# Low halves of the node features: which engine makes them, and when

**Profile.** How to read it: one execution, slowest core, us unless ns; L and a number is a source line. 1 busy time by engine, 2 the same in 40 slices (tenths; PEclk the granted TensorE clock), 3 DMA queues, 4 the chain that set the end, 5 groups by cost and what they waited for, 6 DMA issues and landing times.

```text
span 1794.1 us, 29875 instructions
## 1 busy us (share of the span) xinstructions
PE 1606.6 (90%) x9608; PEld 914.6 (51%) x9609; DVE 1158.1 (65%) x2322; ACT 835.2 (47%) x1118; POOL 721.4 (40%) x614
## 2 busy tenths in 40 slices
PE   0789999998399999899999989999998999999987
PEld 0344444443246666554566655556666554665653
DVE  7788787785554665855565585645557664555665
ACT  2211111212455765644655565455657444556553
POOL 4001111112354544825444473544447434445552
PEclk9999999999599999999999999999999999999999
DMA  5000000000527866701777780057779203688631
GB/s 179 24 1 0 0 0 0 0 0 0 171 56 133 162 131 122 158 7 30 128 136 140 125 183 28 3 113 137 140 130 181 67 1 77 127 156 144 117 93 57
DMA packets 450851, 154.99 MB, mean 86 GB/s; under 512 B 423312, under 2 KB 434314, under 8 KB 450710
## 3 DMA queue, kind: packets, MB, share of 16 engines
q1 hardware_dynamic: 449746, 151.76, 42.0%
q10 hardware_dynamic: 964, 1.51, 0.3%
HBM read 43.18 MB, written 5.18 MB: 27 GB/s over the span
## 4 chain that ended last, share of the span: by engine, by line
PE 49%; DMA 6%; issue 5%; ACT 5%; DVE 4%; POOL 3%; SPq 2%; POOLq 0%; DVEq 0%; ACTq 0%
PE ps L1528 6%; DMA pT<-p 5%; PE ps L64 5%; PE ps L65 4%; PE ps L66 4%; PE psB L1508 4%; PE psA L1508 4%; PE psA L64 3%; PE psA L65 3%; PE psA L66 3%; PE psB L64 2%; PE psB L66 2%; PE psB L65 2%; PE ps L1542 2%; POOL p L1018 2%
## 5 line engine op out<-in xcount | busy, mean ns | idle before, releaser
L1018 POOL TENSOR_TENSOR p<-pr,p 128x1280 f16<-128x1280 f32 x160 | 422.5, 2643 | 444.8 <-ACT p L1144 419.5
L393 DVE TENSOR_SCALAR oh_src<-iota,ids 128x1250 f16<-128x1250 f16 x352 | 191.1, 543 | 69.4 <-PE p_cnt L573 32.6
L573 PE MATMUL p_cnt<-oh_src,oh_dst 128*128 128x512 f16 (+1 forms) x1056 | 210.0, 344 | 27.1 <-DVE oh_dst L395 27.1
L1144 ACT ACTIVATE p<-pr 128x1280 f16<-128x1280 f32 x160 | 203.2, 1270 | 15.7 <-DMA pT<-p 1.8
L1528 PE MATMUL ps<-pT,v 128*128 128x256 f16 (+3 forms) x1600 | 184.3, 270 | 13.7 <-DMA pT<-p 13.5
L1337 DVE SCALAR_TENSOR_TENSOR x<-ps,small,x 128x512 f32<-128x512 f32 (+1 forms) x160 | 119.8, 748 | 99.5 <-PE ps L66 98.5
L1528 PEld LDWEIGHTS ps<-pT,v 128*128 128x128 f16 (+1 forms) x1600 | 154.9, 98 | 49.4 <-issue 22.8
L573 PEld LDWEIGHTS p_cnt<-oh_src,oh_dst 128*128 128x128 f16 x1056 | 88.6, 98 | 145.7 <-DVE oh_dst L395 83.5
L1137 ACT ACTIVATE pr<-psB,small 128x1250 f32<-128x1250 f32 (+1 forms) x80 | 103.9, 1299 | 120.9 <-DVE small L1302 120.9
L1137 ACT ACTIVATE pr<-psA,small 128x1250 f32<-128x1250 f32 x80 | 103.3, 1291 | 104.4 <-DVE small L1302 104.4
L1302 DVE CUSTOM_DVE_ANT_0 psA<-psA,edges 128x1250 f32<-128x1250 f32 x80 | 116.8, 1460 | 45.2 <-PE psA L1508 44.8
(11 more groups left out here) (264 smaller groups left out, 3414.4 us busy)
## 6 DMA issues: line engine op xcount, KB each, us to landing
wstage<-in_m_w SPq DMA_DIRECT2D x16, 512.0 KB
pT<-p SPq DMA_TRANSPOSE x320, 3.6
wstage<-in_w_cond SPq DMA_DIRECT2D x8, 512.0 KB
pT<-in_wv SPq DMA_DIRECT2D x32, 128.0 KB, 3.2
pT<-in_wo SPq DMA_DIRECT2D x32, 128.0 KB, 2.9
wstage<-in_wq SPq DMA_DIRECT2D x6, 512.0 KB
wstage<-in_wk SPq DMA_DIRECT2D x6, 512.0 KB
x_scratch<-x SPq DMA_DIRECT2D x1, 2560.0 KB, 9.0
```

The source lines that it names most:

```text
L393: dve.tensor_scalar(oh_src[:, slot, :], iota[:], ids[:, 0, bass.ds(i * SLOTS + slot, 1)], None, ALU.is_equal)
L573: last = pe.matmul(p_cnt[:, a:b], oh_dst[:, slot, :], oh_src[:, slot, a:b], start=False, stop=False)
L1018: pool.tensor_tensor(p16[:, n % 2, 1, :], pr[:, n % 2, :], p16[:, n % 2, 0, :], ALU.subtract).then_inc(p16_lo, 1)
L1144: act.activation(p16[:, n % 2, 0, :], pr[:, n % 2, :], ACT.Copy).then_inc(p16_hi, 1)
```

**Old kernel.**

| what | before |
|---|---|
| median of 3 runs (lowest to highest) | 1795.57 us (1794.03 to 1796.16) |
| the profiled execution: its own time / span of its instructions | 1795.91 / 1794.1 us |
| granted TensorE clock, mean | 0.984 |
| busy over the span: PE, DVE, ACT, POOL | 90%, 65%, 47%, 40% |
| busy in 0 to 54.40 us: PE, DVE, ACT, POOL | 11.32, 34.45, 12.57, 21.94 us |
| busy in 54.40 to 86.40 us: PE, DVE, ACT, POOL | 26.75, 29.74, 10.20, 0.00 us |
| ids land; VectorE converts them | 9.79 us |
| seven angle operations on VectorE (lines 349 to 356) | 12.00 to 19.39 us |
| TensorE's products of the id spans (line 545), 2.72 us | from 20.46 us |
| the range chain's first copy (line 365), 0.99 us | 23.29 us |
| two more operations of the range chain on 10x316 (lines 366 and 367) | 0.37 and 0.54 us |
| ranges known (line 386 begins) | 48.33 us |
| the first segment's 24 counting matmuls, eight one-hot pairs (line 573) | 5.22 us from 55.21 us |
| load of the neighbour weights, from issue to landing | 5.0 us |
| conditioning and the cleared padding (line 468 begins) | 86.26 us |

**Computes.**

```python
# x (1250, 512); src, dst (40000,), sorted by dst; node_vec1 (1250, 1)
agg = segment_sum(x[src], dst, n)
cnt = segment_sum(ones, dst, n)
agg = agg / maximum(cnt, 1.0)[:, None]
h = x @ w_self.T + agg @ w_neigh.T + bias
x = layernorm(x + relu(layernorm(h) * gamma + beta))
...
ph = node_vec1 * freqs                      # 32 frequencies
emb = concatenate([sin(ph), cos(ph)], axis=-1)
cond = silu(emb @ f_w1 + f_b1) @ f_w2 + f_b2
for i in range(4):                          # conditioned norms, edge attention, MLP
    ...
x = layernorm(x + blocks(x, cond, src, dst))
```

**Change tried.** The rests `xT_lo` and `x_lo` are subtracted on VectorE between segments of the first tile instead of on GpSimd ahead of it. The low half of the self weights moves from before the last segment to behind it. The first four angle operations on VectorE stand ahead of the ids' conversion, the other three behind the copies of the turned ids. The first conditioning product (`f1`) on TensorE stands behind the first segment. The loads of x and its transpose are queued ahead of the conditioning weights, and the noise ahead of three constants; `const` has a semaphore of its own.

```diff
@@ -195,15 +195,15 @@
                     sp.dma_start(ids_raw[full:full + 1, i, NG - 1, rest:P],
                                  ids_in[E - (P - rest):E].rearrange("(c e) -> c e", c=1)).then_inc(ld_ids, 16)
+            sp.dma_start(stage[:].rearrange("p (k n) -> p k n", k=KD),
+                         io["xT"].rearrange("(k p) n -> p k n", p=P)).then_inc(ld_xT, 16)
+            sp.dma_start(x[:, 0:NT - 1, :], io["x"][0:(NT - 1) * P, :].rearrange("(t p) d -> p t d", p=P)).then_inc(ld_x, 16)
+            sp.dma_start(x[0:TAIL, NT - 1, :], io["x"][(NT - 1) * P:N, :]).then_inc(ld_x, 16)
             sp.dma_start(f1[:], io["f_w1"]).then_inc(ld_f, 16)
             sp.dma_start(fb1[:], io["f_b1"].rearrange("(p a) -> p a", a=1)).then_inc(ld_f, 16)
             for q in range(4):
                 sp.dma_start(f2[:, 32 * q:32 * q + CE], io["f_w2"]).then_inc(ld_f, 16)
                 sp.dma_start(fb2[32 * q:32 * q + CE, :], io["f_b2"].rearrange("(p a) -> p a", a=1)).then_inc(ld_f, 16)
-            sp.dma_start(stage[:].rearrange("p (k n) -> p k n", k=KD),
-                         io["xT"].rearrange("(k p) n -> p k n", p=P)).then_inc(ld_xT, 16)
-            sp.dma_start(x[:, 0:NT - 1, :], io["x"][0:(NT - 1) * P, :].rearrange("(t p) d -> p t d", p=P)).then_inc(ld_x, 16)
-            sp.dma_start(x[0:TAIL, NT - 1, :], io["x"][(NT - 1) * P:N, :]).then_inc(ld_x, 16)
             for i, w in enumerate((io["w_self_T"], io["w_neigh_T"])):
                 sp.wait_ge(stage_free, i + 1)
                 sp.dma_start(stage[:, 0:KD * D].rearrange("p (k d) -> p k d", k=KD),
@@ -224,12 +224,6 @@
             pool.memset(mhalf[:], -0.5).then_inc(gp, 1)
-            pool.wait_ge(ac, 1)
-            pool.tensor_tensor(xT_lo[:, :, 0:N], stage[:].rearrange("p (k n) -> p k n", k=KD), xT_hi[:, :, 0:N],
-                               ALU.subtract).then_inc(stage_free, 1)
-            pool.wait_ge(ac, 2)
-            pool.tensor_tensor(x_lo[:], x[:], x_hi[:], ALU.subtract).then_inc(split_done, 1)
-
             pool.wait_ge(gp, 1)
             pool.wait_ge(ld_vec, 48)
             for t in range(NT):
@@ -251,12 +245,12 @@
         @block.scalar
         def _(act):
-            act.dma_start(const[:], io["const"]).then_inc(ld_const, 16)
+            act.dma_start(const[:], io["const"]).then_inc(ld_first, 16)
+            act.wait_ge(padded, 2)
+            act.dma_start(noise[:, 0:N], io["noise"].partition_broadcast(2 * FREQ)).then_inc(ld_noise, 16)
             act.dma_start(ident[:], io["ident"]).then_inc(ld_const, 16)
             act.dma_start(iota[:], io["iota"].partition_broadcast(P)).then_inc(ld_const, 16)
             act.dma_start(quad_no[:], io["quad_no"].partition_broadcast(NT)).then_inc(ld_const, 16)
-            act.wait_ge(padded, 2)
-            act.dma_start(noise[:, 0:N], io["noise"].partition_broadcast(2 * FREQ)).then_inc(ld_noise, 16)
             for i, v in enumerate((io["bias"], io["gamma"], io["beta"])):
                 act.dma_start(vecs[:, i, :], v.partition_broadcast(P)).then_inc(ld_vec, 16)
@@ -333,6 +327,13 @@
                 dve.wait_ge(dv, chain[0])
+            nf = 2 * FREQ
+            dve.wait_ge(ld_noise, 16)
+            dve.wait_ge(ld_first, 16)
+            link(dve.tensor_scalar(turns[:], noise[:], const[0:nf, C_FREQ:C_FREQ + 1], None, ALU.mult))
+            link(dve.tensor_scalar(noise[:], turns[:], MAGIC, MAGIC, ALU.add, ALU.subtract))
+            link(dve.tensor_tensor(turns[:], turns[:], noise[:], ALU.subtract))
+            link(dve.tensor_scalar(turns[:], turns[:], const[0:nf, C_PHASE:C_PHASE + 1], None, ALU.add))
             dve.wait_ge(ld_ids, 16 * 7)
             dve.tensor_copy(ids_row[:], ids_raw[:]).then_inc(rows_ready, 1)
             dve.wait_ge(rows_ready, 1)
@@ -342,24 +343,16 @@
                 for g in range(NG):
                     last = dve.tensor_copy(span10[:, i, g, :], span[:, i, g:g + 1].to_broadcast([P, NT]))
             last.then_inc(span_ready, 1)
-            dve.wait_ge(ld_const, 64)
-
-            nf = 2 * FREQ
-            dve.wait_ge(ld_noise, 16)
-            link(dve.tensor_scalar(turns[:], noise[:], const[0:nf, C_FREQ:C_FREQ + 1], None, ALU.mult))
-            link(dve.tensor_scalar(noise[:], turns[:], MAGIC, MAGIC, ALU.add, ALU.subtract))
-            link(dve.tensor_tensor(turns[:], turns[:], noise[:], ALU.subtract))
-            link(dve.tensor_scalar(turns[:], turns[:], const[0:nf, C_PHASE:C_PHASE + 1], None, ALU.add))
+            for i in range(2):
+                dve.wait_ge(ids_T, i + 1)
+                last = dve.tensor_copy(ids[:, i, :], bank[i][:, 0:NG * P])
+                last.then_inc(ids_ready, 1)
             link(dve.tensor_scalar(noise[:], turns[:], MAGIC, MAGIC, ALU.add, ALU.subtract))
             link(dve.tensor_tensor(turns[:], turns[:], noise[:], ALU.subtract))
             half = 0.49999994
             dve.tensor_scalar(turns[:], turns[:], half, -half, ALU.min, ALU.max).then_inc(angle_ready, 1)
-            for i in range(2):
-                dve.wait_ge(ids_T, i + 1)
-                last = dve.tensor_copy(ids[:, i, :], bank[i][:, 0:NG * P])
-                last.then_inc(ids_ready, 1)
-
-            dve.wait_ge(ld_const, 64)
+
+            dve.wait_ge(ld_const, 48)
             dve.wait_ge(span_T, 2)
             for i in range(2):
                 link(dve.tensor_copy(spanT[:, i, :], bank[i][0:NT, 0:NQUAD * SLOTS]))
@@ -455,6 +448,16 @@
                 dve.wait_ge(e_ready, 3)
                 dve.tensor_tensor(turns[0:CE, :], turns[0:CE, :], noise[0:CE, :], ALU.mult).then_inc(silu_ready, 1)
+            def features_low():
+
+                dve.wait_ge(ac, 1)
+                dve.tensor_tensor(xT_lo[:, :, 0:N], stage[:].rearrange("p (k n) -> p k n", k=KD), xT_hi[:, :, 0:N],
+                                  ALU.subtract).then_inc(stage_free, 1)
+
+            def rows_low():
+                dve.wait_ge(ac, 2)
+                dve.tensor_tensor(x_lo[:], x[:], x_hi[:], ALU.subtract).then_inc(split_done, 1)
+
             def weights_low(i):
                 dve.wait_ge(ac, 3 + i)
                 dve.scalar_tensor_tensor(w_lo[:, i], stage[:, 0:KD * D].rearrange("p (k d) -> p k d", k=KD), WS,
@@ -485,10 +488,11 @@
                     before = dve.value_load(ranges[0:1, 4, bass.ds(t, 1)], min_val=0, max_val=NQUAD * NT)
                     bounds = segments_of(nc, dve, first_quad, size, end, NQUAD)
                     count = in_register(dve, t + 2)
-                    dve.wait_ge(ld_const, 64)
+                    dve.wait_ge(ld_const, 48)
                     dve.wait_ge(ids_ready, count)
                     segment(bounds, before, 0)
                 if first:
+                    features_low()
                     silu_input()
                 if mid:
                     counts_split(t - 1)
@@ -503,11 +507,12 @@
                 if counts:
                     segment(bounds, before, 2)
                 if first:
-                    weights_low(0)
+                    rows_low()
                 if counts:
                     segment(bounds, before, 3)
                     next_ids(bounds, before)
                 if first:
+                    weights_low(0)
                     conditioning()
                 if isinstance(t, int) and t == 1:
                     conditioning_halves()
@@ -531,7 +536,8 @@
         @block.tensor
         def _(pe):
             pe.wait_ge(rows_ready, 1)
-            pe.wait_ge(ld_const, 64)
+            pe.wait_ge(ld_first, 16)
+            pe.wait_ge(ld_const, 48)
             for i in range(2):
                 for g in range(NG):
@@ -551,11 +557,6 @@
             pe.matmul(bank[0][0:1, 2 * NT:3 * NT], lohi[:, 2:3], const[0:NT, C_LOWER:C_LOWER + NT], start=True,
                       stop=True).then_inc(lohi_T, 1)
-            pe.wait_ge(ld_f, 160)
-            pe.wait_ge(emb_ready, 1)
-            for a, b in COLS_PAD:
-                last = pe.matmul(p_t[0:CE, a:b], f1[:], noise[:, a:b], start=True, stop=True)
-            last.then_inc(f1_done, 1)
             pe.wait_ge(ranges_ready, 1)
             pe.wait_ge(padded, 10)
@@ -615,6 +616,14 @@
                     bounds = segments_of(nc, pe, start, size, end, NQUAD * NT)
                     clear_counts()
                     segment(bounds, 0)
+                if first:
+
+                    pe.wait_ge(ld_f, 160)
+                    pe.wait_ge(emb_ready, 1)
+                    for a, b in COLS_PAD:
+                        last = pe.matmul(p_t[0:CE, a:b], f1[:], noise[:, a:b], start=True, stop=True)
+                    last.then_inc(f1_done, 1)
+                if counts:
                     segment(bounds, 1)
                 if second:
                     pe.wait_ge(split_done, 1)
```

More of the change, by code:

```diff
@@ L150, in graph_layer @@
         p_t = ps("p_t", 3 * 512)
-        ld_const, ld_ids, ld_noise, ld_f, ld_x, ld_xT, ld_w, ld_vec = (
-            sem(n) for n in ("ld_const", "ld_ids", "ld_noise", "ld_f", "ld_x", "ld_xT", "ld_w", "ld_vec"))
```

(2 more changed lines are left out.)

**Estimate beforehand.** VectorE's chain of small operations was taken to set the first tile's start, then its one-hots the pace. 27.6 - 11.2 - 5.1 left about 11 us, giving 1784.6 us, 8 in 10 between 1779.5 and 1790.

**Outcome.** Change in run time: -0.67%.

The kernel after takes 1784.33 us (median, 1782.91 to 1784.91), beside 1795.87 us for the kernel before on the same chip: a ratio of 0.9933 with a 95% interval of 0.9916 to 0.9950. It is faster, by 11.5 us between the medians, and the forecast was 1784.6 us.

What follows compares the result with a forecast made beforehand.

Steps and rivals of the forecast that it cites:

- The main cause: Ahead of the first tile: two 10x316 VectorE operations, slow exactly while GpSimd subtracted, lose about 18.5 us.
- the first one-hot: Start of the first tile's one-hots on VectorE: near 26.8 us instead of 54.44, 27.6 us earlier.
- the late weights: End of first tile: neighbour weights' 5.0 us load and 1.91 us rounding delay the counts' copy some 5.1 us beyond conditioning.
- The gain from the angle work: Before the first tile: angle work mostly moves into idle time; range chain starts near 17.6 us instead of 23.29, 5.7 us.
- The f1 product's term: Ahead of the first tile: the 4.45 us f1 product no longer precedes the clearing, for some 3.4 us.
- The earlier load of x: Load queue at the start: 5 MB of x, now ahead, might hold the ids back 5 us; part of the slower case.
- What the subtractions give back: Between first-tile segments: VectorE makes both low halves in 5.5 and 5.7 us, together 11.2; f1 product hides beneath the first.
- the forecast's strongest way to a slower kernel: First tile: VectorE needs GpSimd's subtraction time, 8.4 us more, and x delays the ids 5 us; about 1798 us.
- The step that failed: Behind the first tile's counts' copy: everything shifts by the about 11 us left there.

**Why the prediction was right, and where it missed.**

**The main cause was as forecast: GpSimd's two subtractions held VectorE, and the change took them off GpSimd.** Ahead of the first tile two small VectorE operations (10x316) took 9.51 and 9.87 us beside GpSimd subtractions of 9.43 and 10.11 us. Without those they took 0.47 and 0.31 us, in the kernel after and also with the move made alone. With the reordering made alone GpSimd's subtractions held two other operations, on 10 and 60 numbers, for 9.22 and 9.81 us. The Trainium skill, "SBUF — State Buffer", section "Who interferes with whom", has the rule for it: VectorE and GpSimd share a pair of ports, which is a lock held for the whole instruction, and VectorE operations with two SBUF inputs, casts and `tensor_scalar` are among those that can need it. The trace agrees, with 9.51 us for a two-input operation, 9.87 us for a `tensor_scalar` and 9.81 us for the cast.

The two freed operations make 18.60 of the 28.53 us by which the first one-hot came earlier. The earlier start of the range chain makes 7.26 us, and the f1 product, no longer ahead of TensorE's clearing of the counts, 2.66 (VectorE's wait for that clearing fell from 5.92 to 3.26 us). The first tile gives back 15.67 us, with the subtractions and the late weights, and the stretch from its copy to the second tile's 1.55. That leaves the 11.31 us at the second tile's copy.

**But neither part earns the gain by itself.** The forecast was for the whole change and did not ask what each part is worth. The parts are the reordering (angle operations, f1 product, loads) and the move (both subtractions to VectorE, the self weights' low half behind the last segment). The timings, with the profiled starts of three events in us (the three kernels with a part of the change, or with a line moved, were timed beside a kernel before of 1794.67 us, and each ratio is to the kernel before beside it):

| kernel | first one-hot | first tile's copy | second tile's copy | time (ratio to before) |
|---|---|---|---|---|
| before | 54.44 | 86.38 | 117.14 | 1795.87 us |
| reordering alone | 44.64 | 79.28 | 111.30 | 1788.62 us (0.9971) |
| move alone | 35.52 | 83.81 | 116.44 | 1793.96 us (1.0002) |
| both (after) | 25.91 | 73.52 | 105.83 | 1784.33 us (0.9933) |
| both, self weights' low half before the last segment | 26.73 | 69.81 | 100.58 | 1777.25 us (0.9909) |

Up to the first one-hot the parts add up: 9.80 and 18.92 us apart, 28.53 together. Behind it they don't. At the second tile's copy they are worth 5.84 and 0.70 us apart, 11.31 together, 4.77 more than their sum. So the move is worth only 0.70 us net without the reordering and 5.47 us with it, although it frees 18.60 us. From the first one-hot to the first copy the reordering alone lengthens the tile by 2.70 us, as the f1 product now stands bare behind the first segment, where VectorE waited 3.13 us for it. The move alone lengthens it by 16.35 us, both by 15.67. That makes 3.38 us of the 4.77, and most of it is the f1 product, which costs nothing with a VectorE subtraction above it: from the first one-hot to the first conditioning operation behind that product it is 10.43 us with the move alone and with both, but 8.36 with the reordering alone where the kernel before has 5.13. From the first copy to the second, the reordering alone costs 1.26 us, the move alone 1.87 and both 1.55, as the slow stretch of TensorE (granted clock 0.58, 0.50 and 0.53) is paid once: 1.58 us. The one-hots' own starts take 0.19 off.

**The first one-hot** was forecast at 26.8 us and came at 25.91. The gain from the angle work was under-sized: the range chain's first copy was forecast near 17.6 us and came at 16.03, because the noise had landed by 5.46 us and the first four angle operations were over at 9.6, before the ids (converted at 9.77). Four operations before the ids land and three under TensorE's span products was right; only the size, 5.7 us where 7.3 were measured, was off. The f1 product's term was over-sized, 3.4 us where 2.66 were measured. The earlier load of x, feared to hold the ids back by 5 us, held them back by little if at all: they were converted at 9.77 us after, and at 9.81 and 10.59 in the two other kernels with the new order of loads, beside 9.79 and 9.46 in the two with the old.

**What the subtractions give back** was sized from a smaller one on VectorE (2.28 us for 2,048 columns) at 5.5 and 5.7 us; they took 5.36 and 5.47, together 10.8 instead of 11.2. They did not take GpSimd's 9.43 and 10.11 us there, as the forecast's strongest way to a slower kernel had it. The f1 product hid beneath the first, as forecast, but at 2.32 us, not the 4.45 that it had taken ahead of the first tile.

**The late weights**: the self weights' low half, now behind the last segment, frees the shared buffer later, so the neighbour weights' load and ScalarE's rounding of them were forecast to keep the first tile's copy of the counts 5.1 us beyond the conditioning. It started at 73.52 us, 5.2 us behind the padding cleared at 68.28. With the self weights' low half back before the last segment that wait was gone, and the second tile's copy came 5.25 us earlier: 3.71 us at the first tile's copy and 1.54 behind it, where TensorE's clock then stayed at 1.00. So this one place cost nearly half as much as the whole change brought.

**The step that failed: that everything behind the first tile's copy would shift by as much as the copy.** The copy came 12.86 us earlier, where a start near 75.5 us, 10.9 earlier, had been forecast (the forecast's own terms add up to 11.3), and the second tile's copy only 11.31. The missing 1.55 us are TensorE's clock: it had stood idle for 9.57 us, waiting for the copy, and then had a granted clock of 0.53 for the turn and the first matmuls of the second tile, mostly the 1.2 GHz level, where the kernel before had 1.00, 2.4 GHz. The ten transposes of the turn took 2.37 instead of 1.29 us. From the first copy to the second it is 30.76 and 30.77 us in the two kernels whose clock stayed at 1.00 there (before, and with the self weights' low half early), and 32.02 to 32.63 us in the three where it fell to 0.50 to 0.58. The forecast had no such term. That the time still came within 0.3 us of the 1784.6 forecast is partly luck: the copy came 1.96 us earlier than forecast, and the clock took 1.55 of them back. The Trainium skill, "TensorE: Matmul & The Clock Gate", Part 1, says that the throttled clock is the default and activity releases it; the trace agrees, with 0.50 granted at the end of that idle time and 1.00 where it was only 2.13 us and the self weights' low half came early. That the idle time alone brings the clock down is not shown, as the last paragraph below tells.

**What to carry to other kernels.**

When a tiny VectorE operation takes as long as the GpSimd instruction beside it, price the GpSimd instruction, not VectorE's: here 0.47 us of work cost 9.51. Moving the start of such an operation only changes which operation is held; moving the GpSimd work to an engine with a place for it cures it, and the gain is what that engine doesn't pay back (here the move alone gained nothing that could be measured, 1793.96 us), so look for something to run under the moved work, as the f1 product did. After a move, ask which shared buffer is now freed later and which engine's program order stands behind its next load: here that cost 5 us, and one line undid it.

**What the runs showed of the hardware that had not been expected.**

The hold on VectorE caught even the smallest operations: an addition of 10 numbers was held for 9.22 us. With two GpSimd instructions in a row, VectorE got one operation done between them and was caught again, in both kernels that show it (9.51 then 9.87 us, and 9.22 then 9.81).

The same six float32 matmuls of the f1 product took 4.45 us as the first long TensorE work of the kernel (before, and with the move alone) and 2.32 us behind the first segment's matmuls. The granted clock over these 4.45 us reads 1.00 in the kernel before and 0.50 with the move alone. Columns: stretch in us and its length, busy time and count of PE, PEld, DVE, ACT and POOL, granted clock, DMA share, GB/s. First the kernel before:

```profile
47.60:52.05 4.45, 4.45 (x11) 0.77 (x8) 0.69 (x5) 0.00 (x0) 0.00 (x0) 1.00 0.00 0
```

the move alone:

```profile
28.70:33.15 4.45, 4.45 (x10) 0.79 (x8) 0.69 (x5) 2.75 (x2) 0.00 (x0) 0.50 0.00 0
```

The same matmuls in the same time can hardly have run at two clocks. In the kernel before this stretch lies ahead of the first change of that column, near 70 us; there the matmuls' own times tell more than it does. The 2.32 us, 0.52 of 4.45, fit the full clock (1.00) that the column shows over them in the kernel after.

With the reordering alone the clock fell too, to 0.58 from 83 to 86 us, although TensorE had stood idle for only 2.28 us before the turn, about as long as in the kernel before, where it kept 1.00. Two stretches of the reordering alone, in the same columns:

```profile
80.60:83.00 2.40, 1.56 (x11) 1.21 (x12) 2.40 (x8) 2.23 (x2) 0.00 (x0) 0.81 0.01 3
83.00:86.00 3.00, 3.00 (x11) 1.36 (x10) 0.88 (x4) 1.50 (x2) 0.00 (x0) 0.58 0.00 0
```

Why it fell there was not settled. It fell inside the first tile as well: to 0.50 from 38.5 to 41.8 us in the kernel after, behind 4.38 us of idle TensorE, and to 0.57 from 72 to 74 us in the kernel before, behind 3.05 us.
